# A deformable convolution and a spectral filter block on one core: GpSimd pauses, an index one pass further ahead, full-height weight sums and a reordered prologue

**Profile.** How to read it: one execution, slowest core, us unless ns; L and a number is a source line. 1 busy time by engine, 2 the same in 40 slices (tenths; PEclk the granted TensorE clock), 3 DMA queues, 4 the chain that set the end, 5 groups by cost and what they waited for, 6 DMA issues and landing times.

```text
span 698.3 us, 9401 instructions
## 1 busy us (share of the span) xinstructions
PE 511.4 (73%) x3678; PEld 288.3 (41%) x3678; DVE 323.9 (46%) x800; ACT 167.2 (24%) x421; POOL 393.8 (56%) x407
## 2 busy tenths in 40 slices
PE   6969981565628286987599677985555719999998
PEld 4536151343415033543155233552423405555566
DVE  6469837995066060862057040495543322833000
ACT  1216010122213022312033001342211204433222
POOL 1158787887878877178725876058787872000000
PEclk9979755577668676997689586996858768999999
DMA  8624399223232322032302231022223230000000
GB/s 171 136 78 114 111 316 322 75 62 98 61 99 69 90 77 61 19 96 65 101 2 73 71 98 39 1 62 83 81 64 111 63 98 1 8 2 1 9 1 8
DMA packets 43764, 54.03 MB, mean 77 GB/s; under 512 B 24664, under 2 KB 34142, under 8 KB 43721
## 3 DMA queue, kind: packets, MB, share of 16 engines
q0 software_dynamic: 13824, 37.77, 18.6%
q1 hardware_dynamic: 23841, 13.42, 7.3%
q10 hardware_dynamic: 6056, 2.26, 1.4%
HBM read 50.12 MB, written 3.30 MB: 77 GB/s over the span
## 4 chain that ended last, share of the span: by engine, by line
PE 61%; issue 16%; another core or an unknown queue 13%; DVE 5%; ACT 3%; DMA 1%; SPq 1%; DVEq 0%; ACTq 0%
PE bank L897 31%; PE bank L909 8%; PE bank L768 4%; PE bank L842 3%; PE bank L832 2%; ACT u_conv L668 2%; PE bank L928 1%; PE bank L801 1%; PE bank L740 1%; PE bank L749 1%; PE bank L803 1%; PE bank L853 1%; PE bank L778 1%; DVE G L461 1%
## 5 line engine op out<-in xcount | busy, mean ns | idle before, releaser
L271 POOL DMA_INDIRECT G<-corner_table,idx x288 | 284.4, 987 | 180.6 <-issue 103.7
L897 PE MATMUL bank<-filt,u_hi 128*64 128x512 f16 x1280 | 230.1, 417 | 65.7 <-ACT u_conv L668 34.4
L668 ACT ACTIVATE u_conv<-bank,f_scale 128x256 f32<-128x256 f32 x256 | 106.1, 471 | 307.9 <-remote 165.6
L897 PE MATMUL bank<-filt,u_lo 128*64 128x512 f16 x640 | 146.5, 415 | 9.1 <-issue 8.6
L897 PEld LDWEIGHTS bank<-filt,u_hi 128*64 128x64 f16 x1280 | 83.4, 115 | 146.2 <-issue 66.6
L909 PE MATMUL bank<-u_conv,mixw 128*64 128x256 f32 (+1 forms) x640 | 89.6, 371 | 29.4 <-issue 28.8
L277 POOL MEMSET rest<- 128x1024 f32 x112 | 106.9, 954 | 5.5
L465 DVE TENSOR_TENSOR V<-G 128x576 f32<-128x576 f32 x32 | 24.3, 758 | 139.4 <-PE bank L833 77.4
L461 DVE TENSOR_TENSOR G<-G,bank 128x2304 f32<-128x2304 f32 x32 | 81.5, 2548 | 8.8 <-DMA G<-corner_table,idx 4.9
L909 PEld LDWEIGHTS bank<-u_conv,mixw 128*64 128x64 f32 x640 | 51.9, 151 | 52.7 <-issue 40.9
L897 PEld LDWEIGHTS bank<-filt,u_lo 128*64 128x64 f16 x640 | 45.6, 117 | 51.8 <-issue 26.5
(11 more groups left out here) (159 smaller groups left out, 396.1 us busy)
## 6 DMA issues: line engine op xcount, KB each, us to landing
filt<-filter_rows SPq DMA_DIRECT2D x16, 514.0 KB, 6.6
G<-corner_table,idx POOLq DMA_INDIRECT x288
corner_table<-n_uT SPq DMA_DIRECT2D x12, 128.0 KB, 3.9
mixw<-in_x_dram SPq DMA_DIRECT2D x2, 512.0 KB, 4.7
filt<-in_L_ffn_M_phi_plus_dram SPq DMA_DIRECT2D x8, 128.0 KB, 5.4
out_dram<-o_sb ACTq DMA_DIRECT2D x8, 128.0 KB, 1.9
filt<-n_L_ffn_M_phi_minus_dram ACTq DMA_DIRECT2D x4, 128.0 KB, 4.0
corner_table<-n_uT ACTq DMA_DIRECT2D x4, 128.0 KB, 3.3
```

Of the source, the lines that this page charges most:

```text
L271: pool.indirect_dma_start(G[:, k, tap, :], None, corners[bp], bass.IndirectOffsetOnAxis(ap=idx[:, q % 2, k, tap:tap + 1], axis=0)).then_in ...
L668: act.activation(u_conv[:, g % 2, k, b2], conv_ps[b2][:, 2 * P * k:2 * P * k + 2 * P].rearrange("c (p a) -> c p a", p=2), ACT.Copy, scale= ...
L897: last = pe.matmul(conv_ps[b2][C * src:C * src + C, :].rearrange("c (k p a) -> c k p a", k=2, p=2), u[:, NJ * bp + j2, b2, src], h, start= ...
```

**Timings so far.**

- time, median of 3 runs: 706.02 us (704.07 to 711.77)
- profiled execution, its own time: 700.11 us
- span of the profile: 698.3 us
- TensorE busy: 511.4 us (73%)
- GpSimd busy: 393.8 us (56%): gathers 284.4 us (x288), rests 106.9 us (x112, 954 ns each)
- VectorE busy: 323.9 us (46%)
- ScalarE busy: 167.2 us (24%)
- chain that ended last: PE 61%, "issue" 16%, "another core or an unknown queue" 13%, DVE 5%

**Computes.**

```python
# x: (4, 64, 32, 32) float32, T = 1024 tokens after flattening the image
x = x + conv(_ln_c(x))          # _ln_c: normalise over channels
t = _to_tokens(x)
t = t + ffn(_ln_t(t))           # _ln_t: normalise over channels
return _from_tokens(t, x)

# conv: deformable 3x3 convolution, batch norm, SiLU
offset = conv2d(x, offset_w, offset_b, 1, 1)
mask = sigmoid(conv2d(x, mask_w, mask_b, 1, 1))
out = deform_conv2d(x, offset, mask, weight, 1, 1)   # bilinear gather of 4 corners for each of 9 taps
scale = bn_gamma / sqrt(bn_var + BN_EPS)
out = (out - bn_mean) * scale + bn_beta
out = out * sigmoid(out)

# ffn: four branches on the first T, T/2, T/4, T/8 tokens, summed with (hard) softmax weights
# each branch, with K = 16 filters phi and scales s = sigma ** 0.25:
U_plus, U_minus = causal_convolution(phi, u), alternating_sign_convolution(phi, u)
si = einsum('btkd,k,kde->bte', U_plus, s, M_plus[i]) + einsum('btkd,k,kde->bte', U_minus, s, M_minus[i])
si = si + sum_over_lags(u, M_u[i])                   # 3 lags
```

**Change tried.** Five things are changed. The indices and weights of pass q+2 are computed right after the last weighing of pass q, where before those of pass q+1 were computed in the middle of pass q, after two of its four weighings. The rest is eight memsets of 960 columns instead of seven of 1024. The mixing matrices of both signs lie above each other on 128 partitions, so that one matmul with a diagonal of signed weights does what two matmuls with 64 partitions did, and each is loaded in one transfer per branch and sign. Five of nine warm-up matmuls are left out. On VectorE the filter rows are made before the masks, the first two weighings stand before the indices of the next pass, and three inverse square roots (batch norm variance by row and by column, sigma) are one. The filter rows are stored before the second pair's table.

```diff
-WARM_UP = 9
-REST, RESTS = 1024, 7
+WARM_UP = 4
+REST, RESTS = 960, 8
...
-        ident_swap = sb("ident_swap", [P, 3, P])
+        ident_swap = sb("ident_swap", [P, 4, P])
         ident, swap = ident_swap[:, 0, :], ident_swap[:, 1, :]
-        fold = ident_swap[:, 2, 0:C]
+        fold, signs = ident_swap[:, 2, 0:C], ident_swap[:, 2:4, :]
...
+        w_diag = u_conv[:].rearrange("s g k b p a -> s (g k b p a)")[:, 0:BRANCHES * 2 * P].rearrange("s (r p d) -> s r p d", r=BRANCHES, p=2)
...
-        m_raw = filt[:, late:late + 4096].rearrange("d (r m k e) -> d r m (k e)", r=BRANCHES, m=2, k=8)
+        m_raw = filt[:, late:late + 4096].rearrange("d (r k e) -> d r (k e)", r=BRANCHES, k=K)
...
         def load_matrices(engine, i, m, branches):
             for r in branches:
-                for kh in range(2):
-                    engine.dma_start(m_raw[C * kh:C * kh + C, r, i, :].rearrange("d (k e) -> d k e", k=8),
-                                     ap(m, (r * K + 8 * kh) * C * C, [[C, C], [C * C, 8], [1, C]])).then_inc(s_mats, 16)
+                engine.dma_start(m_raw[C * i:C * i + C, r, :].rearrange("d (k e) -> d k e", k=K),
+                                 ap(m, r * K * C * C, [[C, C], [C * C, K], [1, C]])).then_inc(s_mats, 16)
...
+            sp.wait_ge(f_rows_ready, 1)
+            sp.dma_start(ap(hankel, 0, [[4 * HROW, K], [1, 4 * HROW]]), f_rows.rearrange("k p h c -> k (p h c)")
+                         ).then_inc(f_rows_stored, 16)
             for b2 in range(2):
                 for cy in range(2):
...
-            sp.wait_ge(f_rows_ready, 1)
-            sp.dma_start(ap(hankel, 0, [[4 * HROW, K], [1, 4 * HROW]]), f_rows.rearrange("k p h c -> k (p h c)")
-                         ).then_inc(f_rows_stored, 16)
             sp.wait_ge(f_rows_stored, 16)
             load_filters(range(8))
...
-                both = ident_swap[:, 2, :].rearrange("c (h d) -> c h d", h=2)
                 for r in range(BRANCHES):
-                    for v in range(3):
-                        dst = w_diag[:, r, v, :].rearrange("c (h d) -> c h d", h=2)
-                        if v == 0:
-                            last = dve.tensor_scalar(dst, both, br[:, 9, r:r + 1], None, ALU.mult)
-                            continue
-                        for h in range(2):
-                            sign = 1.0 if h == v - 1 else -1.0
-                            last = dve.tensor_scalar(dst[:, h], both[:, h], br[:, 9, r:r + 1], sign, ALU.mult, ALU.mult)
+                    last = dve.tensor_scalar(w_diag[:, r], signs, br[:, 9, r:r + 1], None, ALU.mult)
                 last.then_inc(w_diag_ready, 1)
 
+            def inverse_roots():
+
+                dve.wait_ge(s_bn, 16 * 7)
+                link(dve.tensor_scalar(roots[:, 0, 0:C], roots[:, 0, 0:C], BN_EPS, None, ALU.add))
+                rsqrt(roots[:, 1], roots[:, 0], roots[:, 2])
+
             def spectrum_scales():
-                rsqrt(sig[:, 1, :], sig[:, 0, :], sig[:, 2, :])
-                link(dve.tensor_tensor(sig[:, 1, :], sig[:, 1, :], sig[:, 0, :], ALU.mult))
-                rsqrt(sig[:, 3, :], sig[:, 1, :], sig[:, 2, :])
-                link(dve.tensor_tensor(sig[:, 3, :], sig[:, 3, :], sig[:, 1, :], ALU.mult))
+                link(dve.tensor_tensor(sig[:, 0, :], roots[:, 1, C:C + K], roots[:, 0, C:C + K], ALU.mult))
+                rsqrt(sig[:, 2, :], sig[:, 0, :], sig[:, 1, :])
+                link(dve.tensor_tensor(sig[:, 2, :], sig[:, 2, :], sig[:, 0, :], ALU.mult))
...
             def main_weights():
-                dve.wait_ge(s_bn, 16 * 6)
                 bn = bn_row[C:C + 1]
-                tmp = expo[C:C + 1]
-                link(dve.tensor_scalar(bn[:, 3, :], bn[:, 3, :], BN_EPS, None, ALU.add))
-                rsqrt(tmp[:, 0, :], bn[:, 3, :], tmp[:, 1, :])
-                link(dve.tensor_tensor(bn[:, 0, :], bn[:, 0, :], tmp[:, 0, :], ALU.mult))
+                link(dve.tensor_tensor(bn[:, 0, :], bn[:, 0, :], roots[C:C + 1, 1, 0:C], ALU.mult))
...
                 dve.wait_ge(s_w, 16)
-                link(dve.tensor_scalar(bn_col[:, 1:2], bn_col[:, 1:2], BN_EPS, None, ALU.add))
-                rsqrt(st2[0:C, 0, 0:1], bn_col[:, 1:2], st2[0:C, 1, 0:1])
-                link(dve.tensor_tensor(bn_col[:, 0:1], bn_col[:, 0:1], st2[0:C, 0, 0:1], ALU.mult))
+                link(dve.tensor_tensor(bn_col[:, 0:1], bn_col[:, 0:1], roots[0:C, 1, 0:1], ALU.mult))
...
             branch_logits()
+            dve.memset(vT[C:C + 1, :, 4, :], 1.0).then_inc(ones_ready, 1)
             offsets(0, 0)
             positions(0, slice(0, BLK, 2))
             branch_weights()
             offsets(0, 1)
             positions(0, slice(1, BLK, 2))
+            filter_rows()
             masks(0)
             weights(0)
+            weigh(0, 0, 0)
+            normalise_pixels(1, (0, 1))
+            weigh(0, 0, 1)
             positions(1)
             weights(1)
-            normalise_pixels(1, (0, 1))
-            weigh(0, 0, 0)
+            inverse_roots()
             main_weights()
-            weigh(0, 0, 1)
-            filter_rows()
             offsets(1, 0)
             offsets(1, 1)
-            dve.wait_ge(n_ready, 3)
-            dve.memset(vT[C:C + 1, :, 4, :], 1.0).then_inc(ones_ready, 1)
             weigh(0, 1, 0)
             finish(0, 0)
...
             masks(1)
+            positions(2)
+            weights(2)
             weigh(1, 0, 0)
             weigh(1, 0, 1)
             for q in range(1, NQ):
-                if q + 1 < NQ:
-                    positions(q + 1)
-                    weights(q + 1)
                 weigh(q, 1, 0)
                 weigh(q, 1, 1)
+                if q + 2 < NQ:
+                    positions(q + 2)
+                    weights(q + 2)
                 finish(q, 0)
...
                     for kh in range(2):
-                        rows = slice(C * kh, C * kh + C)
                         b = 2 * p + kh
                         if r:
                             pe.wait_ge(mats_ready, 4 * (r - 1) + b + 1)
-                        pe.matmul(bank[b][:], w_diag[rows, r, 0, :], m_raw[rows, r, 0],
-                                  start=(r == 0), stop=False, skip_group_check=True)
-                        pe.matmul(bank[b][:], w_diag[rows, r, 1 + p, :], m_raw[rows, r, 1],
-                                  start=False, stop=(r == BRANCHES - 1), skip_group_check=True).then_inc(mats_summed, 1)
+                        pe.matmul(bank[b][:], w_diag[:, r, p, :], m_raw[:, r, 512 * kh:512 * kh + 512],
+                                  start=(r == 0), stop=(r == BRANCHES - 1), skip_group_check=True).then_inc(mats_summed, 1)
...
+    one = np.eye(C)
+    signs = [np.block([[one, one], [h * one, -h * one]]) for h in (1, -1)]
```

More of the change, by code:

```diff
@@ L106, in metaformer_kernel @@
         u_lo = sb("u_lo", [P, NQ, 2, 2, C], F16)
-        rest = sb("rest", [P, REST])
         f_max = sb("f_max", [K, 4])
         f_diag = sb("f_diag", [K, K])
-        sig = sb("sig", [P, 4, K])
+        sig = sb("sig", [P, 3, K])
+        roots = sb("roots", [P, 3, C + K])
         f_scale = sb("f_scale", [P, K])
@@ L116, in metaformer_kernel @@
         u_conv = sb("u_conv", [P, 2, 2, 2, 2, P])
-        w_diag = u_conv[:].rearrange("s g k b p a -> s (g k b p a)")[:, 0:BRANCHES * 3 * P].rearrange("s (r v d) -> s r v d", r=BRANCHES, v=3)
+        w_diag = u_conv[:].rearrange("s g k b p a -> s (g k b p a)")[:, 0:BRANCHES * 2 * P].rearrange("s (r p d) -> s r p d", r=BRANCHES, p=2)
+        rest = sb("rest", [P, REST])
         o_sb = sb("o_sb", [P, 2, 2 * P])
@@ L157, in metaformer_kernel @@
             sem(n) for n in ("s_ident", "s_const", "s_woff", "s_w", "s_bn", "s_phi", "s_mats", "s_small"))
-        ones_ready = sem("ones_ready")
+        ones_ready, roots_set = sem("ones_ready"), sem("roots_set")
         zeroed, border_stored = sem("zeroed"), sem("border_stored")
@@ L187, in metaformer_kernel @@
         pool_marks, pe_marks, dve_marks, act_marks = (sem(f"{n}_marks") for n in ("pool", "pe", "dve", "act"))
-        N_SMALL = 3
-        N_MATS = 5 * BRANCHES
+        N_SMALL = 2
+        N_MATS = 3 * BRANCHES
         block = ctx.enter_context(nc.Block())
@@ L301, in _ @@
             dve.memset(ones[:], 1.0).then_inc(ones_ready, 1)
+            dve.memset(roots[:, 0, 0:C], 1.0).then_inc(roots_set, 1)
             dve.memset(f_rows, 0.0)
@@ L530, in _ @@
             dve.wait_ge(f_scale_ready, 1)
-            dve.scalar_tensor_tensor(f_scale[:], scale_ps[:, 0:K], 1.0 / U_SCALE, sig[:, 3, :], ALU.mult, ALU.mult
+            dve.scalar_tensor_tensor(f_scale[:], scale_ps[:, 0:K], 1.0 / U_SCALE, sig[:, 2, :], ALU.mult, ALU.mult
                                      ).then_inc(f_scale_done, 1)
@@ L555, in _ @@
         def _(act):
-            for i, v in enumerate((sigma, log_weights, gumbel)):
-                dst = sig[:, 0, :] if i == 0 else br[:, i - 1, :]
```

(18 more changed lines are left out.)

**After the run.** Change in run time: -1.8%.

The kernel after takes 686.58 us (median of 10 runs, 683.38 to 693.88), the kernel before, timed beside it, 704.91 us (694.56 to 714.9). The ratio is 0.982, with a 95% interval of 0.977 to 0.988: about 12.7 us faster. Some executions of either kernel take up to 3% longer than its fastest, so this ratio and the others given with an interval compare undisturbed executions alone, and the plain medians need not agree with them.

A forecast was written before the change was run, and what follows sets the result against it. From about 130 us on, the prediction took TensorE to be the bound, held back while GpSimd gathers. From 706 us it took off 6 to 8 for the prologue and about nothing for indices and rests: 699 us, range 689 to 709.

The forecast's parts named there:

- a term put at nothing: Main part: earlier indices remove most of GpSimd's waits for them, but TensorE runs freely in those; counted as nothing.
- The step that failed: Main part: each microsecond of gathering costs TensorE about half a microsecond, so closed-up gathers lose the same total earlier.
- The prologue step: Prologue: four warm-up matmuls instead of nine let TensorE go on 3.5 us sooner; first convolution 6 to 8 us earlier.
- The filter scale: Prologue: one inverse square root less ahead of the filter scale and the second u saves about 4.3 us more.
- The longer rest: GpSimd's rests: half a microsecond longer each, 8 us over 16, but TensorE works in them, so near zero.
- TensorE runs freely in a wait of GpSimd: Main part: a microsecond in which GpSimd waits costs TensorE nothing.
- The rival, 714 us from gathers without pauses: Ends of passes: unpaused gathers and longer rests leave TensorE waiting, adding 8 us; slower by over 1% had chance 0.13.

**Why the prediction was right in size and wrong in its reasons.**

The direction and the size were about right: 7 us faster was forecast, and the ratio of 0.982 makes 12.7 us. Of the 706 us that the forecast started from, this ratio makes 693, inside its range of 689 to 709; the plain median of 686.58 lies 2.4 us below it. That the size came near is luck: the prologue, from which all of the 7 us were to come, brought no earlier start, and the gain came from a term put at nothing.

**The main cause is the earlier indices, which were counted as worth nothing.** Put alone into the kernel before, they give 0.982 of its time (0.974 to 0.990); taken alone out of the kernel after, they leave 0.997 (0.990 to 1.003). Nothing else in the change is needed for its gain; the one measurement that does not fit this is told with the prologue below.

**The step that failed** was: each microsecond of gathering costs TensorE half a microsecond, so closing up the gathers only moves the loss. That rate was an average over windows of 50 us, and the two windows that it came from do not give one rate: TensorE loses 0.56 us per busy microsecond of GpSimd in one, 0.35 in the other, and by their difference 0.89. Within a run of gathers the loss is very uneven. One run of 18 gathers before the change, with the rest ahead of it (rest from 210.1, gathers from 217.4; PE's busy time is the first after the comma, the granted clock the third figure from the end):

```profile
210.10:217.40 7.30, 5.34 (x37) 3.64 (x39) 6.17 (x15) 1.79 (x5) 6.69 (x8) 0.62 0.06 19
217.40:224.90 7.50, 7.50 (x67) 4.56 (x63) 3.06 (x3) 4.45 (x12) 5.98 (x6) 1.00 0.33 90
224.90:232.40 7.50, 5.05 (x45) 2.85 (x42) 3.07 (x3) 1.04 (x3) 5.67 (x7) 1.00 0.36 105
232.40:240.60 8.20, 0.58 (x1) 0.00 (x0) 0.00 (x0) 0.00 (x0) 6.37 (x8) 0.52 0.38 112
```

In the first 7.5 us of gathers TensorE does 67 matmuls, in the last 8.2 us one. Averaged over nine such runs its busy share is 0.97, 0.92 and 0.80 in the first three windows of 2.5 us, and 0.30 to 0.44 in the rest. So what a gather costs depends on how many went before it without a pause.

After the change the same number of gathers goes in part in shorter runs: indices are there early, and each block of nine waits only until its own buffer is used up. This happens in two of the thirteen runs of 18 behind the prologue. One such pass (rest from 335.9, wait, nine gathers from 354.9, wait, the next nine from 375.3):

```profile
335.90:343.50 7.60, 5.96 (x28) 2.69 (x29) 4.11 (x3) 1.57 (x4) 7.19 (x9) 0.54 0.06 18
343.50:354.90 11.40, 11.40 (x101) 6.75 (x99) 0.76 (x1) 4.95 (x12) 0.01 (x2) 1.00 0.01 1
354.90:365.80 10.90, 7.88 (x73) 4.46 (x69) 1.93 (x5) 2.22 (x6) 8.46 (x9) 0.89 0.32 97
365.80:375.30 9.50, 9.50 (x82) 5.01 (x80) 8.78 (x24) 2.78 (x7) 0.05 (x1) 0.95 0.05 15
375.30:387.30 12.00, 12.00 (x112) 7.33 (x108) 6.38 (x4) 4.40 (x11) 9.56 (x10) 1.00 0.35 100
```

TensorE is busy for 46.73 of these 51.4 us, through 18 gathers. Summed from the start of the filter convolutions (134.5 us) to the end of the last rest, by windows cut at GpSimd's runs (a matmul that lies across a cut counts on both sides):

| | before: us | matmuls | after: us | matmuls |
|---|---|---|---|---|
| gathers | 290.0 | 1293 | 289.8 | 1377 |
| rests | 91.3 | 361 | 98.9 | 514 |
| waits of GpSimd | 62.3 | 584 | 44.8 | 368 |

The waits shrink by 17.5 us and do 216 matmuls fewer, as the prediction held; but gathers of the same length do 84 more and the rests 153 more. In the gathers the two split runs account for it: TensorE was busy for 38.2 of their 46.7 us (0.82), in the eleven whole runs for 143.4 of 243.1 (0.59), and before the change for 172.5 of 290.0 (0.59). In the rests, one behind a short run began with TensorE still at pace (79 matmuls in 7.61 us), and some is owed to rests that are 7.6 us longer in sum, but most of the 153 lies in rests behind whole runs, and why is not shown. With the earlier indices alone, and rests of the old length (91.4 us), it was 555 matmuls in the rests.

**That run length is the cause and not the gathers' earlier end** was tested on the old index order: with three of the rest's seven memsets moved to the middle of the run, nine gathers at a time, and nothing else changed, the kernel took 622.39 us, where before took 711.37 at its fastest on the same chip. The gathers and the rest are the same in sum. Its runs of nine gathers kept TensorE busy for 226.1 of 286.6 us (0.79).

**The prologue step failed too.** Leaving out five warm-up matmuls was to bring everything forward by 3.5 us, and the first filter convolution by 6 to 8. It started at 134.92 where it had started at 134.20; in the four traces with the new prologue it started between 132.40 and 139.76, in three with the old one between 134.14 and 135.50. The first gather did come earlier, at 29.38 instead of 31.24, but part of the lead went to the identity: its tile, a third larger for the signed diagonals, landed after 6.2 us instead of 4.7, and TensorE's first matmul started at 7.46 instead of 6.04 (7.37 to 7.46 in the four traces with the new tile, 6.04 to 6.15 in the four with the old). The rest was lost in a run of gathers. The second pair's pixels were ready 3 us later (66.60 beside 63.55), because filter rows and a weighing now stand ahead of them, so the transposes for the offset convolutions began at 66.66 beside 66.33, about as forecast, while the gathers, being early, began at 63.26 beside 65.49. In both kernels TensorE was held from about 76 us; by then 32 of these matmuls were done, before the change 46, and they ended at 95.7 instead of 93.0. Where the rests were split and the prologue left as before, the first filter convolution started at 129.35. The filter scale was 2.89 us earlier, but the second u was not. The new prologue with the old index order and a rest of the old length measured 0.983 (0.976 to 0.991), with the longer rest 0.997 (0.990 to 1.003). The first of these does not fit the earlier indices as the only cause; its fastest run, 691.0 us, lies only 0.3% below the fastest of before beside it (693.18). What the prologue gives by itself, and whether the rest's length matters to it, stays open.

**Two steps held.** The longer rest is worth nothing that shows: alone it gave 0.998 (0.993 to 1.004). And TensorE runs freely in a wait of GpSimd: it was busy for all 29.10 us of the longest one.

**The rival, 714 us from gathers without pauses,** did not come, because the pauses did not vanish: GpSimd's waits were 44.8 us in sum where they had been 62.3, and some of them moved into runs of gathers.

What holds the engines is not settled. The rows call it "issue" or an unnamed releaser, and ScalarE is held as well: before the change its copy of y waited until 243.44, though the matmuls that it reads ended at 226.8, and came out 2.87 us after the rest that began at 240.57.

```profile
225.54 1.27 PE L842 MATMUL bank<-vT,w_main 128*64 128x128 f32 x20
...
227.89 0.84 ACT L668 ACTIVATE u_conv<-bank,f_scale 128x256 f32<-128x256 f32 x2 [2.78 <-remote]
243.44 0.27 ACT L639 COPY y_chan<-bank 128x128 f32<-128x128 f32 x1 [14.71 <-remote]
```

The DMA engines are not full meanwhile: their share is 0.38 in the stretch in which TensorE does one matmul. The Trainium skill, DMA: Bandwidth & Descriptors, section "Queues, rings and completion order", says that a DMA engine takes turns between the queues that have work, a packet at a time; by that alone another queue's transfers would get through among the gathers. The trace has no such transfer to let through: from 226.8 to 243.8 us, until both engines had gone on, all 577 packets in the DMA records, which list loads of instructions as well, are of the gathers' own queue. So the engines wait for no transfer of another queue that these records show, and what they do wait for stays open.

The clock falls with it: the granted clock was 1.00 in the first 15 us of the run shown, while TensorE was busy for 12.55 of them, and 0.52, close to its lower level of 1.2 GHz, in the stretch with one matmul. What that costs was not measured apart. The Trainium skill, TensorE: Matmul & The Clock Gate, section "What's actually happening", says that the slow clock is the default and activity releases it; the traces agree, with a mean granted clock of 0.801 before, 0.811 after and 0.869 with the rest split, beside busy shares of TensorE of 0.73, 0.74 and 0.76.

**What to carry to other kernels.**

When one engine's work slows another's, do not take the cost as a rate per unit of work from wide windows: cut windows at the start of each run and see how the cost grows inside it. Where the cost rises inside a run, the same pauses, cut shorter and spread, can be worth more than the rest of a change: here three and four memsets per nine gathers in place of seven per 18 gave about an eighth of the time (622.39 beside 711.37 us). Other lengths and places were not tried. And follow a gain in the prologue to the first instruction of the main part: here it was lost on the way.

**What the runs showed of the hardware that was not expected.**

- On average over nine runs of 18 indirect gathers in the kernel before, TensorE's busy share was 0.80 to 0.97 for the first 7.5 us and 0.30 to 0.44 after that. In the prologue's runs single matmuls came about 1.4 us apart with "issue" ahead of each. In the rests ahead of these nine runs TensorE's busy share was 0.37 in the first 2.3 us and 0.88 from 2.5 to 4.8 us.
- ScalarE was held at the same time, with its data ready for over 16 us (226.8 to 243.44), while the DMA records show no packet of another queue than the gathers' and the DMA engines' share was 0.32.
- Rests of 2.98 and 4.00 us in turn, after nine gathers each, left TensorE busy for 0.91 and 0.98 of the first 2.5 us of the gathers behind them, and the middle stage did 2357 matmuls in 389 us, where it did 2189 in 439 us with 7.02 us after 18.
